# A fused cross-attention and gated FFN on one core: block-diagonal keys for the maxima, one buffer for them, and prologue and tail in another order

## What was changed

Keys for the maxima: `kmp` holds the high parts of the keys under two masks (even and odd head of a pair), and `kmh` becomes one buffer of block diagonals over all 128 rows and 8 heads of a half, filled by copies between equal partitions: by VectorE and by transfers from ScalarE's queue for the first batch, by `place_blocks` on SyncE's queue for the others. ScalarE writes the first batch's `kmp` from PSUM. The remainder keys `kr` have one buffer in place of two and are placed at the start of a round. The transfers of the prologue stand in another order, the waits for the weight splits go to where the split weights are read, two score units and a query projection go from the prologue into round 0, value products go from the tail into round 7, and the tail's order is another. The diff is cut to its core.

```diff
...
+        scales = sb("scales", [P, 2])
         heads_of = sb("heads_of", [P, 8])
-        head_mask = sb("head_mask", [P, 4])
         pair_mask = sb("pair_mask", [P, 2])
+        gb_pair = sb("gb_pair", [P, 2, 2])
...
-        kmh = sb("kmh", [P, 2, KC, 4, M], F32R)
+        kmp = sb("kmp", [P, KC, 2, M], F32R)
         kml = sb("kml", [P, KC, 2, M], F32R)
+        kmh = sb("kmh", [P, KC, 8, M], F32R)
         kb = sb("kb", [P, 2, G, 2, M], F32R)
-        kr = sb("kr", [P, 2, G, P], F32R)
+        kr = sb("kr", [P, G, P], F32R)
...
+            def place_blocks(b, kc):
+                sp.wait_ge(masked, b + 1)
+                sp.wait_ge(b_read, unit(2 * b - 1, kc, UNITS))
+                for r in range(4):
+                    sp.dma_start(kmh[32 * r:32 * r + 32, kc, 2 * r:2 * r + 2, :].bitcast(F32),
+                                 kmp[32 * r:32 * r + 32, kc, :, :].bitcast(F32)).then_inc(blocks[kc], 16)
             def stack_high_keys(b, r):
-                own = slice(2 * (r % 2), 2 * (r % 2) + 2)
                 for row in (ROW_HI, ROW_LO):
                     sp.dma_start(kb[row:row + 32, b % 2, r:G:4, :, 0:M].bitcast(F32),
-                                 kmh[32 * r:32 * r + 32, b % 2, :, own, :].bitcast(F32)).then_inc(keys_stacked[r], 16)
+                                 kmp[32 * r:32 * r + 32, :, :, :].bitcast(F32)).then_inc(keys_stacked[r], 16)
...
-                sp.wait_ge(masked, KC * (b + 1))
...
+                if t % 2 == 1 and t + 1 < BLOCKS:
+                    place_blocks((t + 1) // 2, 1)
...
+                if t % 2 == 0 and t + 2 < BLOCKS:
+                    place_blocks(t // 2 + 1, 0)
...
-            sp.wait_ge(masked, KC)
-            for r in range(4):
+            sp.wait_ge(masked, 1)
+            for r in range(2):
                 stack_high_keys(0, r)
             sp.wait_ge(qh_ready, KC)
-            stack_high_queries(0, 0)
+            for r in range(2):
+                stack_high_queries(0, r)
             sp.wait_ge(low_masked, 1)
-            stack_low_keys(0, 0)
+            for r in range(2):
+                stack_low_keys(0, r)
             sp.wait_ge(ql_ready, KC)
-            stack_low_queries(0, 0)
-            stack_high_queries(0, 1)
-            stack_low_keys(0, 1)
-            stack_low_queries(0, 1)
+            for r in range(2):
+                stack_low_queries(0, r)
             place_maxima(0, 0)
             for r in (2, 3):
+                stack_high_keys(0, r)
                 stack_high_queries(0, r)
                 stack_low_keys(0, r)
                 stack_low_queries(0, r)
...
-                buf, q = t // 2 % 2, u % 2
-                rows_ = slice(QUAD * q, QUAD * q + QUAD)
+                q = u % 2
                 if u == 0:
                     pe.wait_ge(qh_ready, KC * t + kc + 1)
-                    pe.wait_ge(masked, KC * (t // 2) + kc + 1)
+                    if kc == 0:
+                        pe.wait_ge(block_begun, 1)
+                    wait(pe, blocks[kc], 16 * 4 * (t // 2 + kc))
                     wait(pe, ct_copied, 2 * t + kc)
...
                     pe.matmul(ps_b[:, q, :].rearrange("p (i m) -> p i m", i=4),
-                              qh[rows_, kc, P * (u // 2):P * (u // 2) + P], kmh[rows_, buf, kc, :, 0:M0],
+                              qh[:, kc, P * (u // 2):P * (u // 2) + P], kmh[:, kc, 4 * q:4 * q + 4, 0:M0],
                               start=True, stop=True).then_inc(b_ready, 1)
...
                         last = pe.matmul(ps_b[:, q, 4 * M1 * j:4 * M1 * (j + 1)].rearrange("p (i m) -> p i m", i=4),
-                                         qh[rows_, kc, P * j:P * j + P], kmh[rows_, buf, kc, :, M0:M],
+                                         qh[:, kc, P * j:P * j + P], kmh[:, kc, 4 * q:4 * q + 4, M0:M],
...
-                            done = pe.matmul(ps_a[:, n % 2, :], kr[0:ROWS, buf, g, :], xq[0:ROWS, par, g, :],
+                            done = pe.matmul(ps_a[:, n % 2, :], kr[0:ROWS, g, :], xq[0:ROWS, par, g, :],
                                              start=(g == 2 * gr), stop=(g == 2 * gr + 1))
...
+                pe.wait_ge(w_split, 1)
...
+                pe.wait_ge(w_split, 2)
...
                 attend(t, 0, 0)
+                if t == 0:
+                    score_unit(t, 1, 2)
+                    queries(n1, 1, 1)
+                    score_unit(t, 1, 3)
                 score_unit(t, 1, 4)
...
+                if n1 == BLOCKS:
+                    ffn_values(p2, 0, 1)
...
+                if n1 == BLOCKS:
+                    ffn_values(p2, 1, 2)
...
+            queries(1, 0, 0)
             score_units(0, 1, 0, 1)
-            queries(1, 0, 0)
-            score_unit(0, 1, 2)
-            queries(1, 1, 1)
-            score_unit(0, 1, 3)
-            pe.wait_ge(w_split, 2)
...
             z = BLOCKS - 1
-            ffn_values(z - 2, 0, 0)
+            o_transposed(z, 0, 0)
             weigh_values(z, 3)
             for hf in range(2):
                 x2_transposed(z - 1, hf, 1 + hf)
-            ffn_values(z - 2, 1, 0)
             values_transposed(z, 3)
-            for hf in range(2):
-                o_transposed(z, hf, 1 + hf)
-            ffn_keys(z - 1, 0, 0)
-            out_projection(z, 0, 1)
-            out_projection(z, 1, 2)
-            ffn_keys(z - 1, 1, 1)
-            ffn_gate(z - 1, 0, 2)
-            ffn_gate(z - 1, 1, 0)
-            x2_transposed(z, 0, 1)
-            x2_transposed(z, 1, 2)
-            ffn_values(z - 1, 0, 0)
-            ffn_values(z - 1, 1, 1)
-            ffn_keys(z, 0, 2)
-            ffn_keys(z, 1, 0)
-            ffn_gate(z, 0, 1)
-            ffn_gate(z, 1, 2)
-            ffn_values(z, 0, 0)
-            ffn_values(z, 1, 1)
+            o_transposed(z, 1, 1)
+            ffn_keys(z - 1, 0, 2)
+            out_projection(z, 0, 0)
+            out_projection(z, 1, 1)
+            ffn_keys(z - 1, 1, 0)
+            ffn_gate(z - 1, 0, 1)
+            ffn_gate(z - 1, 1, 2)
+            x2_transposed(z, 0, 0)
+            x2_transposed(z, 1, 1)
+            ffn_values(z - 1, 0, 2)
+            ffn_keys(z, 0, 0)
+            ffn_keys(z, 1, 1)
+            ffn_values(z - 1, 1, 2)
+            ffn_gate(z, 0, 0)
+            ffn_gate(z, 1, 1)
+            ffn_values(z, 0, 2)
+            ffn_values(z, 1, 0)
...
+                main = ps_w[:, bank, 0:C].rearrange("p (k m) -> p k m", k=KC)
                 if b == 0:
                     act.wait_ge(columns_ready, 1)
-                    nc.scalar.activation(kt[:, :, :, M0:M].rearrange("p b k m -> p k b m"),
-                                         ps_w[:, bank, C:2 * C].rearrange("p (k b m) -> p k b m", k=KC, b=B)[:, :, :, 0:M1],
+                    rest = ps_w[:, bank, C:2 * C].rearrange("p (k b m) -> p k b m", k=KC, b=B)[:, :, :, 0:M1]
+                    for j in range(2):
+                        nc.scalar.activation(kmp[:, :, j, 0:M0], main, ACT.Identity,
+                                             scale=gb_pair[:, 0, j:j + 1], bias=gb_pair[:, 1, j:j + 1])
+                        last = nc.scalar.activation(kmp[:, :, j, M0:M], rest[:, :, 0], ACT.Identity,
+                                                    scale=gb_pair[:, 0, j:j + 1], bias=gb_pair[:, 1, j:j + 1])
+                    last.then_inc(masked, 1)
+                    nc.scalar.activation(kt[:, :, :, M0:M].rearrange("p b k m -> p k b m"), rest,
                                          ACT.Identity, scale=gb_k[:, 0:1], bias=gb_k[:, 1:2])
-                nc.scalar.activation(kt[:, b, :, 0:M0], ps_w[:, bank, 0:C].rearrange("p (k m) -> p k m", k=KC),
+                nc.scalar.activation(kt[:, b, :, 0:M0], main,
                                      ACT.Identity, scale=gb_k[:, 0:1], bias=gb_k[:, 1:2]).then_inc(kt_copied, 1)
+            def first_blocks():
+                for r in range(4):
+                    act.dma_start(kmh[32 * r:32 * r + 32, 1, 2 * r:2 * r + 2, :].bitcast(F32),
+                                  kmp[32 * r:32 * r + 32, 1, :, :].bitcast(F32)).then_inc(blocks[1], 16)
...
-                exponentials(t, 0, 2)
+                exponentials(t, 0, 0)
+                if t == 0:
+                    q_copy(n1, 1, 1)
+                exponentials(t, 1, 2)
...
+            act.wait_ge(masked, 1)
+            act.wait_ge(block_begun, 1)
+            first_blocks()
             keys_copy(3, ps_o[:, :])
             for hf in range(2):
                 x1_copy(1, hf, 1 + hf)
...
-            q_copy(1, 1, 1)
...
+            o_high(z, 0, 0)
+            o_copy(z, 3)
             for hf in range(2):
                 x2_copy(z - 1, hf, 1 + hf)
-            o_copy(z, 3)
-            for hf in range(2):
-                o_high(z, hf, 1 + hf)
-            ffn_relu(z - 1, 0, 0)
-            ffn_relu(z - 1, 1, 1)
+            o_high(z, 1, 1)
+            ffn_relu(z - 1, 0, 2)
+            ffn_relu(z - 1, 1, 0)
             kact_high(z - 1)
-            ffn_tanh(z - 1, 0, 2)
```

(118 more changed lines are left out.)

## The program it belongs to

```python
xn = layernorm(x)                                # (4, 1024, 256)
q, k, v = xn @ Wq.T, ctx @ Wk.T, ctx @ Wv.T      # split into 16 heads of 16
q = layernorm(q, over the 16 columns of a head) * ln_g + ln_b
k = layernorm(k, over the 16 columns of a head) * ln_g + ln_b
attn = softmax((0.5 * q) @ k.T, over the 154 tokens)
x = x + (attn @ v) @ Wp.T + bp

xn = layernorm(x); xp = xn shifted down by one row (zeros first)
r  = sigmoid((mu_r * xn + (1 - mu_r) * xp) @ W_r.T)
ka = relu((mu_k * xn + (1 - mu_k) * xp) @ W_k.T) ** 2
x  = x + r * (ka @ W_v.T)
```

## Where the time went without the edit

| | us |
|---|---|
| median of 3 executions | 522.36 |
| lowest, highest | 519.68, 533.34 |
| the profiled execution, its own time | 517.85 |
| span of its profile | 516.0 |
| TensorE busy, share of the span | 430.8, 83% |
| VectorE busy | 302.8, 59% |
| ScalarE busy | 219.9, 43% |
| GpSimd busy | 180.0, 35% |

### Its profile

One profiled execution on the slowest core, in us unless ns is written; L12 is line 12 of the kernel. 1 busy time (PEld: TensorE's weight loads), 2 busy tenths in 40 slices (PEclk: granted clock), 3 DMA queues, 4 the chain that ended last, 5 costly groups with the idle time before them and its releaser, 6 DMA issues.

```text
span 516.0 us, 6192 instructions
## 1 busy us (share of the span) xinstructions
PE 430.8 (83%) x1954; PEld 259.9 (50%) x1954; DVE 302.8 (59%) x626; ACT 219.9 (43%) x399; POOL 180.0 (35%) x197
## 2 busy tenths in 40 slices
PE   3876997987898979898889979898889889985665
PEld 3443534454544645465555645556555535653434
DVE  5596645657259666755558835864656546413654
ACT  3533343554335444544444353543444255450402
POOL 3042333123017253506138503605232613353521
PEclk9987588999869999999899897998899899998989
DMA  8136060424102412151106120250006101101011
GB/s 283 47 74 165 1 152 15 114 44 123 42 1 61 105 57 60 40 125 43 42 0 166 41 69 7 73 128 8 1 0 166 41 3 35 49 1 41 1 41 41
DMA packets 23887, 32.29 MB, mean 63 GB/s; under 512 B 2992, under 2 KB 16176, under 8 KB 23856
## 3 DMA queue, kind: packets, MB, share of 16 engines
q1 hardware_dynamic: 21488, 26.40, 20.1%
q0 software_dynamic: 1008, 3.67, 2.1%
q10 hardware_dynamic: 1360, 1.84, 1.1%
HBM read 11.07 MB, written 4.19 MB: 30 GB/s over the span
## 4 chain that ended last, share of the span: by engine, by line
PE 60%; DVE 12%; issue 11%; ACT 7%; POOL 4%; SPq 3%; DMA 2%; ACTq 0%; DVEq 0%; POOLq 0%
PE ps_w L337 10%; PE ps_b L401 6%; PE ps_a L437 6%; PE ps_w L488 6%; PE ps_o L455 6%; PE ps_o L452 5%; PE ps_w L331 4%; PE ps_w L345 4%; PE ps_w L346 3%; PE ps_w L347 3%; PE ps_a L442 2%; DVE st L1007 2%; PE ps_o L463 2%; DVE nmax L956 1%; DVE ka L1019 1%
## 5 line engine op out<-in xcount | busy, mean ns | idle before, releaser
L727 ACT ACTIVATE e<-ps_a 128x512 f32<-128x512 f32 x160 | 96.1, 601 | 221.3 <-PE ps_a L437 159.0
L956 DVE TENSOR_REDUCE nmax<-ps_b 128x4 f32<-128x512 f32 x128 | 86.7, 687 | 103.2 <-PE ps_b L401 102.5
L401 PE MATMUL ps_b<-kmh,qh 64*128 64x512 f32 x128 | 62.7, 529 | 18.6 <-ACT ct L717 11.9
L437 PE MATMUL ps_a<-xq,kb 98*128 98x512 f32 x128 | 66.7, 525 | 4.3 <-POOL wv_low L1345 4.3
L401 PEld LDWEIGHTS ps_b<-kmh,qh 64*128 64x128 f32 x128 | 23.2, 195 | 65.7 <-issue 48.2
L437 PEld LDWEIGHTS ps_a<-xq,kb 98*128 98x128 f32 x128 | 25.4, 199 | 36.4 <-issue 29.2
L488 PE MATMUL ps_w<-ka,w 128*128 128x512 f32 x64 | 33.5, 653 | 9.9 <-DVE ka L1019 9.9
L337 PE MATMUL ps_w<-w,x1t 128*128 128x256 f32 x128 | 35.6, 429 | 6.5 <-ACT rt L768 5.6
L452 PE MATMUL ps_o<-e,vr 128*128 128x512 f32 x64 | 36.9, 660 | 0.0
L337 PE MATMUL ps_w<-w,xd 128*128 128x256 f32 x128 | 34.8, 423 | 2.5 <-DVE xd L1019 2.5
L455 PE MATMUL ps_o<-e,vm 128*32 128x512 f32 x256 | 36.7, 647 | 0.0
(11 more groups left out here) (151 smaller groups left out, 854.2 us busy)
## 6 DMA issues: line engine op xcount, KB each, us to landing
xq<-qh SPq DMA_DIRECT2D x64, 128.0 KB, 2.9
x_in<-x SPq DMA_DIRECT2D x8, 512.0 KB, 3.7
xq<-ql SPq DMA_DIRECT2D x32, 128.0 KB, 2.4
xb<-x SPq DMA_DIRECT2D x8, 512.0 KB, 3.3
out<-rt POOLq DMA_DIRECT2D x7, 512.0 KB, 3.7
kb<-kmh SPq DMA_DIRECT2D x32, 77.0 KB, 2.1
kb<-kml SPq DMA_DIRECT2D x16, 77.0 KB, 2.1
w<-weights ACTq DMA_DIRECT2D x2, 512.0 KB, 8.8
```

Source lines behind the costliest of these rows:

```text
L401: pe.matmul(ps_b[:, q, :].rearrange("p (i m) -> p i m", i=4), qh[rows_, kc, P * (u // 2):P * (u // 2) + P], kmh[rows_, buf, kc, :, 0:M0], ...
L437: done = pe.matmul(ps_a[:, n % 2, :], kb[0:ROWS, buf, h // 2, h % 2, 0:M0], xq[0:ROWS, par, h // 2, :], start=True, stop=True)
L727: nc.scalar.activation(e[:, (EXPS * t + n) % RING, :], ps_a[:, n % 2, :], ACT.Exp).then_inc(e_ready, 1)
L956: ins = dve.tensor_reduce(nmax[:, 0, u // 2, q, :], ps_b[:, q, :].rearrange("p (i m) -> p i m", i=4), AX_X, ALU.max, negate=True)
```

## Timing with the edit

Run time went down by 8.6%.

The changed kernel takes 475.38 us (median of 4, 471.75 to 478.70) against 521.02 us for the kernel before, run beside it: a ratio of 0.9144, 95% interval 0.9042 to 0.9246. The forecast was 511 us. The profiled execution took 476.23 us, its span is 474.4 us (516.0 before). Some executions of one and the same kernel run longer at a lower granted clock, so every ratio here compares the fast ones alone, while the medians hold all.

A forecast was written before the change was run, and what follows sets the result against it. TensorE was taken to bound the six middle rounds, where the change alters little, with the prologue a path of its own. 522.4 less 6 us (prologue) and 5 us (tail) gave about 511 us, range 503 to 520.

The forecast's parts named there:

- the prologue: Before the rounds: earlier transfers put the first exponent matmul near 42 us and the fifth near 53, 6 us gained.
- the tail: After the last key matmul: reordered differences, normalisations on ScalarE and fewer value products on the path give some 5 us.
- rows cost nothing: In the middle rounds: score matmuls over 128 rows in place of 64 take no longer, so the change alters little there.
- a rival: Round 0 waits for normalised queries queued on GpSimd, losing the prologue's lead: 518 us; no chance of its own given.

## Review

### Why the prediction was wrong

**The main cause.** The forecast was 511 us, the time before of 522.4 less 6 us in the prologue and 5 in the tail; the kernel takes 475.38. It became 46 us faster mainly because the score matmuls for the maxima contract 128 rows in place of 64. With 64 rows put back into the changed kernel and all else left, it takes 516.29 us, 0.9977 times the kernel before; with 128 rows put into the old kernel and nothing else, it takes 484.76 us, 0.9408 times, so that the rows bring 30 us by themselves. A lone 64-row matmul among full-height ones kept the weights from being loaded ahead, its own and those of the matmul behind it: at full clock the stretch from the matmul ahead of it to the second behind it took 0.97 us with 64 rows and takes 0.58 us. Each block has 16 score matmuls of 512 columns, 128 in all; in the kernel before, 104 of them stand singly between other matmuls. Over the 60 of these places where the old kernel ran at full clock with 64 rows as with 128, and TensorE waited for nothing, that stretch was longer with 64 rows by 0.38 us in the median. TensorE's busy time fell by 43.3 us with the rows alone and by 46.0 us with the whole change. The Trainium skill, "TensorEngine Tiling (Array Packing)", states in "Key Properties" that changing the tiling mode drains TensorE, and in "Performance Considerations" that a contraction of at most 64 rows is what row tiling is for. By that rule, the traces agree: the loss is there with 64 rows and absent with 65, where a row of zeros alone was added to half of the units (494.63 against 480.21 us, TensorE busy 413.1 against 385.4).

**"A score matmul now contracts 128 rows ..., so rows cost nothing": the step that failed.** The prediction counted nothing for the rounds. It compared the mean durations of two groups, 529 ns for the score matmuls with 64 rows and 525 ns for the key matmuls with 98. But the two kinds alternate, so both means held the price of the switch: the untouched 98-row group fell to 461 ns with the change. That more rows don't cost more was right. That fewer rows may cost more wasn't asked, and the term, set to zero, was worth 30 us alone. The middle rounds, where TensorE is the bound (89.40 us busy of 100), are where it acted: from the first key matmul to the last it took 403.5 us before and 370.4 us with the rows alone.

**The clock, which had no term.** The mean granted clock was 0.920 before and is 0.947. Taken as time at the lower of the two levels, 1.2 GHz, that is 2 x (1 - 0.920) x 516.0 = 83 us against 2 x (1 - 0.947) x 474.4 = 50 us. The other profiles line up by rows: 85 us with 64 rows put back, 67 us with half of the units on 64 rows, 53 and 54 us with 65 and with 128 rows in the old kernel. When the matmuls of the old kernel with 64 and with 128 rows, the same sequence of 1954, are paired one by one and their start-to-start intervals compared, 15 of the 30 us between them lie in pairs that ran at full clock in both, and 15 in pairs where one or both did not. More runs than the profiled ones say the same: beside the experiments, those that the ratios compare had 0.917 to 0.933 in the kernel before, which is 68 to 86 us by the same sum, and 0.944 to 0.953, 45 to 54 us, with 128 rows put into it. So about half of the gain of the rows is the switch itself and half is that less time is spent at the lower level. Why 64 rows bring more of it stays open, and as only one profile of each kernel was paired, the halves are rough.

**The prologue: 6 us were forecast, 1.8 us came.** The prediction said that the transfers start earlier, so that the first key matmul starts near 42 us and the fifth, which needs the remainder keys, near 53 in place of 59.61. The transfers and the first key matmul did come forward, the latter to 44.8 us. But the remainder keys' matmul started at 57.83 us, and not for want of its keys, which GpSimd had placed by 52.6. Ahead of it on TensorE stands a score unit that waited 2.71 us, until 54.30, for a maximum on VectorE; and VectorE took that maximum only behind a chain that the change moved into round 0: query projection, copy on ScalarE (48.20 us), square sums, the deviations (to 53.64). The transposes of block 1's normalised queries, which also stand ahead of it, followed at 55.94 without another wait. The prediction had named a rival, that TensorE waits for those queries because GpSimd makes them behind the remainder keys. That is not what held it: GpSimd stood idle for 1.13 us before it made them, waiting for VectorE's deviations. But they were ready only at 55.80, so both the maximum and the queries hung on the same deviations.

**The tail: some 5 us were forecast, about 3 came.** From the last key matmul to the end it was 60.6 us and is 57.6 (55.2 with 64 rows put back; each is one profile). The value products and the normalisations did leave the path, but the second half of block 6's value products now stands behind block 7's key products, so its gating, output and store come late (store issued at 463.39 us), and ScalarE's last tanh, which overwrites the same buffer, waits 4.8 us for that store to land. The chain shows this as 3.76 us of waiting, and then 1.1 us of GpSimd's work before VectorE goes on at 469.11. In the old tail no such wait stood in the chain.

**The reordering as a whole** was to give the 11 us. With 64 rows it gave nothing that can be measured (0.9977, interval 0.9922 to 1.0033). With 128 rows the two ratios, 0.9144 with it and 0.9408 without, leave 14 us, but they stand against different runs of the kernel before (521.02 and 515.23 us). Against the same ones, the reordered kernel with half of its units on 65 rows has 0.9324 (0.9167 to 0.9481) and the old order with 128 rows 0.9408 (0.9289 to 0.9527): 4 us, within both intervals. So what the reordering is worth with 128 rows isn't settled, nor why it is worth nothing with 64. In the profiles of the two kernels with 64 rows it shortened prologue and tail by 11 us together, while the rounds, into which work had moved, became 5 us longer (403.5 to 408.4).

### What to carry to other kernels

Before a matmul is left at 64 rows to save nothing but zeros, look at the start-to-start intervals around it and at whether its weight load starts before its matmul: a 64-row matmul standing singly between full-height ones stretched them by 0.38 us here at full clock. Filling the contraction with zeros, up to 65 rows or to 128, cost no time there. Fewer than 64 rows were not tried. A mean duration of a group says what lies between its start and its modelled end, not what it does to its neighbours, so compare places, not means.

### What the runs showed that was not expected

Two 64-row matmuls next to each other, one on the lower and one on the upper half of the rows, ran at once. This happens in the rounds, where two score units stand back to back. First the timeline of the kernel before, then that of the same kernel with 128 rows, both at full clock there:

```profile
216.31 0.50 PE L401 MATMUL ps_b<-kmh,qh 64*128 64x512 f32 x2
216.74 0.50 PE L437 MATMUL ps_a<-xq,kb 98*128 98x512 f32 x1
217.08 0.59 PE L488 MATMUL ps_w<-ka,w 128*128 128x512 f32 x1
```

```profile
204.29 0.74 PE L401 MATMUL ps_b<-kmh,qh 128*128 128x512 f32 x2
204.87 0.40 PE L437 MATMUL ps_a<-xq,kb 98*128 98x512 f32 x1
205.10 0.59 PE L488 MATMUL ps_w<-ka,w 128*128 128x512 f32 x1
```

The two of 64 rows start 3 ns apart and end together after 0.50 us, the length of one. The Trainium skill, "TensorEngine Tiling (Array Packing)", "Key Properties", says of different tiles that they can load weights and multiply in parallel; by that rule, the trace agrees. From the start of the pair to the start of the second matmul behind it, it took 0.77 us with 64 rows and 0.81 us with 128. So a pair paid for its own switch and gained 0.04 us, where a single one lost 0.38: the loss lies with the 104 that stand singly. The score matmuls of the 26 remainder keys stand eight in a row and ran two at a time as well; where neither kernel waited, such a stretch, from the matmul ahead of it to the second behind it, took 1.13 us with 64 rows and 1.24 us with 128.
